# Three more landing buffers for the second half of the weight-quantising loads in a fused attention and feed-forward kernel on eight cores

## The chip, the cores and the metric

The kernel runs on the 8 cores of one Trainium2 chip. Each core does the same work on 2 of the 16 batch entries (4096 rows of 1024), and all weights are read by every core. The metric is the device time of the slowest core, in microseconds (us), lower is better.

## The reference

```python
xn = _layernorm(x, axis=-1)
x = x + attn(xn, Wq, Wk, Wv, Wr) + ffn(xn, w_gate, w_up, w_down)

def _weight_quant(w):                       # every weight becomes -1, 0 or +1, times a scale
    scale = 1.0 / jnp.clip(jnp.mean(jnp.abs(w)), 1e-05)
    wq = jnp.clip(jnp.round(w * scale), -1.0, 1.0) / scale
def attn(x, ...):
    alpha = softmax(query * SCALE);  global_query = sum_s(query * alpha)
    p = global_query * key;  beta = softmax(p * SCALE);  global_key = sum_s(p * beta)
    return query + (global_key * value) @ Wr
def ffn(x, ...):                            # bitlinear: activations to 8 bits, weights to three values
    return bitlinear(silu(bitlinear(x, w_gate)) * bitlinear(x, w_up), w_down)
```

The hidden width is 1024 and the inner width of the feed-forward part is 4096, so each of its three weights has 4 M elements.

## The kernel before, in words

Rows are worked in tiles of 128 (32 per core, 16 per batch entry). The stages follow each other:

1. `p1_batch` (twice, one batch entry each): layernorm, rounding of the activations, the Q, K and V products. The K tiles of the running batch entry are kept in `Kst`, 16 tiles of 2 KB per partition from 37.125 KB on. Pass A (`emit_passA`) sums the absolute values of the three large weights beside it.
2. `p2_tile` (16 tiles for each batch entry): K tile times the global query, softmax, and two matmuls that add up the global key. It is a chain that goes from DVE (L473, L476) to ACT (L479, L482), back to DVE (L486 to L492), to PE (L495) and DVE (L499), twice.
3. Pass B (`emit_passB`, 96 blocks, index 0 to 95): it loads 128x1024 f32 of a weight (512 KB), and turns it into three values. Blocks 0 to 31 are w_down (written back to memory), 32 to 63 w_up, 64 to 95 w_gate (both kept on chip). Six blocks are emitted behind each `p2_tile` of the second batch entry, up to block 87; the last eight come behind all of them. For each block there is a load (L540), an activation to `tstA` (L542, ACT), an activation to the target (L546, ACT) and an add (L550, DVE). `tstA` is one buffer.
4. `f1_*`, the first half of the feed-forward part, one tile after another; then `f2*`, the second half and the output.

The loads of pass B rotate over the three queues that can issue: block index modulo 3 is 0 on SP, 1 on ACT, 2 on POOL (GpSimd). Each queue issues in its order, and the ACT queue is also that of the activations. They land in `wf32`, two buffers, the block's index modulo 2. A load that is to overwrite a buffer waits for the activations that read it.

Waits are made by a small bookkeeper (`Prog.op`): a writer waits for the last writer and the readers of its buffer, and for those of every buffer that overlaps it in SBUF. Overlap is taken by allocation: all buffers of two allocations that touch are aliases of each other, whichever part they use. A tile of `wgT_sb` overlaps the scratch tiles of `p2_tile` that way, so the activation of L546 for w_gate waits for the matmuls of the `p2_tile` before it.

The first load of stage 4 is `f1A(0)`: `f_xi` (256 KB), at 37.125 KB, where `Kst` was. Behind it come 8 transposes (L617), a copy to `f_xiT` (L621) and the first matmul (L639). `f1A` is issued on SP, behind the loads of pass B there.

Of the kernel before, what the change touches and what calls it, by code (L numbers as in the profile page):

```python
# [5 lines left out]
F32 = mybir.dt.float32  # L6
BF16 = mybir.dt.bfloat16
AF = mybir.ActivationFunctionType
# [5 lines left out]
D = 1024  # L14
# [82 lines left out]
def _bpp(shape, dtype):  # L97
    n = 1
    for d in shape[1:]:
        n *= d  # L100
    return n * mybir.dt.size(dtype)


def build_nc():
    nc = bass.Bass("TRN2", target_bir_lowering=False)
    pr = Prog()
    o = pr.op
# [24 lines left out]
    def sb(name, shape, dtype, off_kb, nbuf=1):  # L132
        off = int(off_kb * KB)
        h = nc.alloc_sbuf_tensor_at(name, shape, dtype, offset=off)
        end = off + _bpp(shape, dtype)
        assert end <= int(207.8 * KB), (name, end)
        bufs = Buf(name) if nbuf == 1 else [Buf("%s%d" % (name, i)) for i in range(nbuf)]
        bl = bufs if isinstance(bufs, list) else [bufs]
        for (s0, e0, bl0) in allocs:
            if s0 < end and off < e0:  # L140
                for bb in bl:
                    for ob in bl0:
                        bb.aliases.append(ob)
                        ob.aliases.append(bb)
        allocs.append((off, end, bl))
        return h.ap(), bufs
# [13 lines left out]
    bm5, bm5_b = sb("bm5", [128, 1], F32, 19.875)  # L160
    bp5, bp5_b = sb("bp5", [128, 1], F32, 19.9375)
    wsum, wsum_b = sb("wsum", [128, 96], F32, 20.0)
    wstat, wstat_b = sb("wstat", [128, 16], F32, 20.375)
# [35 lines left out]
    wf32_t, wf32_bl = sb("wf32", [128, 2 * D], F32, 197.375, nbuf=2)  # L199
    wf32 = [wf32_t[:, i * D:(i + 1) * D] for i in range(2)]  # L200
# [5 lines left out]
    tstA, tstA_b = sb("tstA", [128, D], BF16, 205.375)  # L206
    wdst_t, wdst_bl = sb("wdst", [128, 2 * D], BF16, 69.125, nbuf=2)
    wdst = [wdst_t[:, i * D:(i + 1) * D] for i in range(2)]
    wgT_sb, wgT_sb_b = sb("wgT_sb", [128, 8 * I], BF16, 69.125)
    wuT_sb, wuT_sb_b = sb("wuT_sb", [128, 8 * I], BF16, 133.125)  # L210
    f_xi_t, f_xi_bl = sb("f_xi", [128, 2 * D], BF16, 37.125, nbuf=2)
# [45 lines left out]
      writes=[iotat_b])  # L257
    o("vector", lambda v: v.tensor_single_scalar(ident[:], iotat[:], 0.0, ALU.is_equal),
      reads=[iotat_b], writes=[ident_b])
# [14 lines left out]
    for w_hh, w_sbb, w_bb in [(wq_h, wq_sb, wq_sb_b), (wk_h, wk_sb, wk_sb_b),  # L274
                              (wv_h, wv_sb, wv_sb_b)]:
        for k in range(8):
# [3 lines left out]
                                     in_=w_hh[k * 128:(k + 1) * 128, :]))(),  # L280
              writes=[w_bb], dma=True)
# [222 lines left out]
    def p1_batch(bi, rate, drip=None):  # L504
# [3 lines left out]
        for s_ in range(NTB + 2):  # L508
# [9 lines left out]
            if drip is not None:  # L518
# [2 lines left out]
    passB = ([("wd", k) for k in range(32)] + [("wu", k) for k in range(32)]  # L521
             + [("wg", k) for k in range(24)] + [("wg", k) for k in range(24, 32)])

    def emit_passB(idx):
        nm, k = passB[idx]
        slot = idx % 2
        if nm == "wd":
            src_ = wdT_h[k * 128:(k + 1) * 128, :]
            ridx = 10
            oap, tgt_b = wdst[slot], wdst_bl[slot]  # L530
        else:
            w_hh = wgT_h if nm == "wg" else wuT_h
            src_ = w_hh[(k // 4) * 128:(k // 4 + 1) * 128, (k % 4) * D:(k % 4 + 1) * D]
            ridx = 8 if nm == "wg" else 9
            tgt = wgT_sb if nm == "wg" else wuT_sb
            tgt_b = wgT_sb_b if nm == "wg" else wuT_sb_b
            oap = tgt[:, (k // 4) * I + (k % 4) * D:(k // 4) * I + (k % 4 + 1) * D]
        o(["sync", "scalar", "gpsimd"][idx % 3],
          (lambda src_=src_, slot=slot:
           lambda s: s.dma_start(out=wf32[slot], in_=src_))(),  # L540
          writes=[wf32_bl[slot]], dma=True)
        o("scalar", (lambda slot=slot, ridx=ridx: lambda s: s.activation(  # L542
            tstA[:], wf32[slot], AF.Sign, scale=wstat[:, ridx:ridx + 1],
            bias=bm5[:, 0:1]))(),
          reads=[wf32_bl[slot], wstat_b, bm5_b], writes=[tstA_b])
        o("scalar", (lambda slot=slot, ridx=ridx, oap=oap: lambda s: s.activation(  # L546
            oap, wf32[slot], AF.Sign, scale=wstat[:, ridx:ridx + 1],
            bias=bp5[:, 0:1]))(),
          reads=[wf32_bl[slot], wstat_b, bp5_b], writes=[tgt_b])
        o("vector", (lambda oap=oap: lambda v: v.tensor_tensor(  # L550
            oap, oap, tstA[:], ALU.add))(),
          reads=[tstA_b, tgt_b], writes=[tgt_b])
        if nm == "wd":
            o("gpsimd" if idx % 2 == 0 else "scalar",
              (lambda k=k, slot=slot: lambda s: s.dma_start(
                  out=swdT_h[k * 128:(k + 1) * 128, :], in_=wdst[slot]))(),
              reads=[tgt_b], writes=[swdT_b[k]], dma=True)
# [3 lines left out]
    def drip_passB(n, limit=None):  # L561
        lim = len(passB) if limit is None else limit
        for _ in range(n):
            if pb_i[0] < lim:
                emit_passB(pb_i[0])
                pb_i[0] += 1

    p1_batch(0, 2)
    for t in range(NTB):
        p2_tile(t)  # L570
    o("vector", lambda v: v.tensor_copy(gk_s[:, 0:D], gkbc[:]),
      reads=[gkbc_b], writes=[gk_s_b])
# [5 lines left out]
    for idx in range(3):  # L578
        o("vector", (lambda idx=idx: lambda v: v.reduce_sum(
            wstat[:, idx:idx + 1], wsum[:, idx * 32:(idx + 1) * 32], axis=AX.X))(),  # L580
          reads=[wsum_b], writes=[wstat_b])
    o("tensor", lambda te: te.matmul(P7[:, 0:16], ones_f[:], wstat[:, 0:16],
                                     start=True, stop=True),
      reads=[ones_b, wstat_b], writes=[P7_b])
    o("vector", lambda v: v.tensor_scalar_mul(wstat[:, 4:7], P7[:, 0:3], 1.0 / (I * D)),
      reads=[P7_b], writes=[wstat_b])
    o("vector", lambda v: v.tensor_scalar_max(wstat[:, 4:7], wstat[:, 4:7], 1e-5),
      reads=[wstat_b], writes=[wstat_b])
    o("vector", lambda v: v.reciprocal(wstat[:, 8:11], wstat[:, 4:7]),
      reads=[wstat_b], writes=[wstat_b])  # L590
    o("vector", lambda v: v.tensor_scalar_mul(wstat[:, 12:15], wstat[:, 4:7], 0.5),
      reads=[wstat_b], writes=[wstat_b])

    for t in range(NTB, NT):
# [3 lines left out]
      reads=[gkbc_b], writes=[gk_s_b])  # L598
# [148 lines left out]
    for k in range(8):  # L747
        o("gpsimd", (lambda k=k: lambda g: g.dma_start(
            out=wr_sb[:, k * D:(k + 1) * D], in_=wr_h[k * 128:(k + 1) * 128, :]))(),
          writes=[wr_sb_b], dma=True)  # L750
    for k in range(32):
        o("sync", (lambda k=k: lambda s: s.dma_start(
            out=wdT_sb[:, k * D:(k + 1) * D], in_=swdT_h[k * 128:(k + 1) * 128, :]))(),
          reads=[swdT_b[k]], writes=[wdT_sb_b], dma=True)
    for h2 in range(2):
        def rsmm(te, h2=h2):
# [9 lines left out]
          reads=[P7_b], writes=[nrs_sb_b])  # L766
    for h2 in range(2):
# [3 lines left out]
          reads=[ones_b, nrs_sb_b], writes=[P7_b])  # L771
        o("vector", (lambda h2=h2: lambda v: v.tensor_copy(
            corr_bc[:, h2 * 512:(h2 + 1) * 512], P7[:]))(),
          reads=[P7_b], writes=[corr_bc_b])
# [154 lines left out]
```

How the kernel before makes its waits and increments, by code:

```python
            def _f(eng):  # L882
                for waits, build, sem, amt in pr.items[engname]:
                    for s_, v_ in sorted(waits.items()):
                        eng.wait_ge(semh[s_], v_)
                    inst = build(eng)
                    inst.then_inc(semh[sem], amt)
                if engname == "sync":
                    for ln in DMA_LANES["DS"]:
                        if pr.counts[ln]:
                            eng.wait_ge(semh[ln], pr.counts[ln])
```

## Time and profile before

| | |
|---|---|
| median of 2 runs | 5309.77 us (5300.53 to 5319.02) |
| the profiled execution | 5299.34 us, span of its slowest core 5297.8 us |
| spans of the eight cores | 5272.7 to 5297.8 us |
| busy of the span | DVE 59%, PE 44%, ACT 40%, POOL 1% |
| mean granted TensorE clock | 0.70 to 0.71 on all cores |

Busy shares are averages over stages. The views are all of the slowest core, in us from the start of its span. Pass B lies from about 1393 to 1903 us; the blocks that the change touches (40 to 95) lie from about 1639 us on.

### The profile page before, as it was taken

How to read it: one execution, taken by the hardware profiler on the slowest of the kernel's cores; microseconds unless marked ns; L12 is line 12 of the kernel's file. 1: busy time of each engine (PE TensorE's matmuls, PEld its weight loads, DVE VectorE, ACT ScalarE, POOL GpSimd, SP SyncE). 2: the span in 40 equal slices, each digit the busy share in tenths (PEclk: the TensorE clock that was granted, in tenths of full speed). 3: DMA queues.
4: the chain of work that ended last, by engine and by line, in shares of the span. 5: the costliest groups of instructions: out<-in, count | busy, mean ns of one | idle time of the engine just before them, and what ended most of it. 6: DMA issues, size and time to landing. Idle time of an engine off the chain costs nothing.

```text
span 5297.8 us, 37466 instructions; the slowest of 8 cores (5272.7 to 5297.8 us)
## 1 busy us (share of the span) xinstructions
PE 2325.8 (44%) x10182; PEld 1023.3 (19%) x10182; DVE 3117.3 (59%) x3457; ACT 2123.5 (40%) x2306; POOL 60.8 (1%) x117
## 2 busy tenths in 40 slices
PE   1443413334200044444444434444444307888888
PEld 0111101111100011121111212112121103444443
DVE  3777657777423347777777777777777721111111
ACT  1222212333235555556555565555655511111111
POOL 1000000000000000000000000000000000000000
PEclk9666656666555566776777777677676657888888
DMA  4222203333233310000000000000000032222221
GB/s 89 78 78 68 74 4 97 102 100 100 78 124 116 105 49 20 20 20 10 20 20 20 20 10 20 20 20 20 10 20 20 16 96 87 86 90 80 85 86 52
DMA packets 89297, 296.03 MB, mean 56 GB/s; under 512 B 10240, under 2 KB 10240, under 8 KB 80896
## 3 DMA queue, kind: packets, MB, share of 16 engines
q1 hardware_dynamic: 36864, 142.62, 7.9%
q10 hardware_dynamic: 39168, 113.26, 6.5%
q0 software_dynamic: 13056, 37.76, 2.8%
q8 instruction: 83, 1.36, 0.1%
q14 instruction: 126, 1.03, 0.1%
HBM read 209.72 MB, written 92.27 MB: 57 GB/s over the span
## 4 chain that ended last, share of the span: by engine, by line
DVE 35%; PE 28%; ACT 19%; issue 10%; DMA 7%; DVEq 1%; ACTq 1%; SPq 0%; POOL 0%; POOLq 0%
DVE fl L701 9%; ACT rA L698 9%; PE PB L639 6%; DVE lh L377 6%; PE PC L642 6%; PE PA L839 4%; PE PC L839 4%; DVE lh L374 3%; PE PB L825 3%; DVE stat L660 3%; DVE fl L707 2%; PE PT L809 2%; ACT z_hqT L813 2%; DMA wdT_sb<-swdT 2%; ACT f_g L648 2%
## 5 line engine op out<-in xcount | busy, mean ns | idle before, releaser
L639 PE MATMUL PB<-wgT_sb,f_xiT 128*128 128x512 bf16 x2048 | 868.1, 424 | 1259.0 <-ACT f_g L648 1162.4
L698 ACT ACTIVATE rA<-fl,cbias 128x1024 bf16<-128x1024 f32 x512 | 587.9, 1148 | 438.7 <-DVE fl L688 283.9
L701 DVE SCALAR_TENSOR_TENSOR fl<-rA,fl 128x1024 f32<-128x1024 bf16 x512 | 627.5, 1226 | 162.1 <-ACT rA L698 161.7
L707 DVE SCALAR_TENSOR_TENSOR fl<-rB,fl 128x1024 f32<-128x1024 bf16 x512 | 624.7, 1220 | 14.9 <-ACT rB L704 11.0
L704 ACT ACTIVATE rB<-fl,cbias 128x1024 bf16<-128x1024 f32 x512 | 586.7, 1146 | 18.0 <-DVE fl L707 16.4
L639 PEld LDWEIGHTS PB<-wgT_sb,f_xiT 128*128 128x128 bf16 x2048 | 219.3, 107 | 1582.8 <-issue 1402.4
L642 PE MATMUL PC<-wuT_sb,f_xiT 128*128 128x512 bf16 x1024 | 473.0, 462 | 0.0
L642 PE MATMUL PA<-wuT_sb,f_xiT 128*128 128x512 bf16 x1024 | 390.2, 381 | 0.0
L648 ACT ACTIVATE f_g<-PB,cgv 128x512 f32<-128x512 f32 x256 | 168.1, 680 | 549.6 <-PE PC L642 537.7
L377 DVE TENSOR_TENSOR lh<-lh,lh 128x1024 f32<-128x1024 f32 x256 | 313.7, 1225 | 28.0 <-DVE lh L374 1.8
L802 ACT COPY z_uT<-PT 128x1024 bf16<-128x1024 bf16 x32 | 32.4, 1012 | 687.9 <-PE PT L798 687.9
L495 PE MATMUL P<-p_w,p_rep 128*128 128x512 bf16 x64 | 37.4, 585 | 594.8 <-DVE p_w L492 564.6
L459 PE MATMUL P<-w_s,rep_s 128*128 128x512 bf16 x64 | 37.4, 585 | 573.9 <-DVE w_s L445 537.4
L651 DVE SCALAR_TENSOR_TENSOR f_h<-PC,cuv,f_g 128x512 f32<-128x512 f32 x128 | 96.1, 751 | 312.2 <-ACT f_g L648 312.2
L408 PE MATMUL PA<-wq_sb,xnT_s 128*128 128x512 bf16 x512 | 181.9, 442 | 172.0 <-DMA wv_sb<-wv 98.7
L849 DVE TENSOR_TENSOR z_a<-z_acc,PB 128x1024 f32<-128x1024 f32 x32 | 39.1, 1222 | 345.8 <-PE PB L825 345.8
L839 PE MATMUL PA<-wdT_sb,z_hqT 128*128 128x512 bf16 x1024 | 229.4, 386 | 0.0
L839 PE MATMUL PC<-wdT_sb,z_hqT 128*128 128x512 bf16 x1024 | 225.5, 381 | 0.0
L299 ACT ACTIVATE wabs<-wf 128x1024 bf16<-128x1024 f32 x96 | 101.5, 1057 | 285.3 <-DMA wf<-wuT 99.8
L374 DVE TENSOR_SCALAR lh<-lh 128x1024 f32<-128x1024 f32 x256 | 177.7, 694 | 28.3 <-DVE lh L377 1.4
L542 ACT ACTIVATE tstA<-wf,bm,wstat 128x1024 bf16<-128x1024 f32 x96 | 118.8, 1237 | 186.4 <-DMA wf<-wdT 79.2
L813 ACT COPY z_hqT<-PT 128x1024 bf16<-128x1024 bf16 x128 | 129.5, 1012 | 137.2 <-PE PT L809 137.2
(132 smaller groups left out, 3366.1 us busy)
## 6 DMA issues: line engine op xcount, KB each, us to landing
shqT<-f_hq SPq DMA_DIRECT2D x32, 1024.0 KB, 4.5
z_hq<-shqT SPq DMA_DIRECT2D x32, 1024.0 KB, 5.5
wf<-wgT ACTq DMA_DIRECT2D x43, 512.0 KB, 3.6
wf<-wdT ACTq DMA_DIRECT2D x43, 512.0 KB, 3.6
wf<-wuT ACTq DMA_DIRECT2D x42, 512.0 KB, 3.6
xbuf<-x SPq DMA_DIRECT2D x32, 512.0 KB, 3.7
z_acc<-sacc ACTq DMA_DIRECT2D x32, 512.0 KB, 6.5
y<-z_y SPq DMA_DIRECT2D x32, 512.0 KB, 2.6
```

The costliest lines, as they stand in the source:

```text
L374: o("vector", (lambda cc=cc: lambda v: v.tensor_scalar(lh2[:], lh1[:], cc, cc, ALU.is_ge, ALU.mult))(), reads=[lh1_b], writes=[lh2_b])
L377: o("vector", lambda v: v.tensor_tensor(lh1[:], lh1[:], lh2[:], ALU.subtract), reads=[lh2_b], writes=[lh1_b])
L408: last = te.matmul(ps[:, h * 512:(h + 1) * 512], lhsT, ws[:, k * D + h * 512:k * D + (h + 1) * 512], start=(k == 0), stop=(k == 7))
L639: last = te.matmul(gps, lhsT, wgT_sb[:, k * I + jj * 512:k * I + (jj + 1) * 512], start=(k == 0), stop=(k == 7))
L642: last = te.matmul(ups, lhsT, wuT_sb[:, k * I + jj * 512:k * I + (jj + 1) * 512], start=(k == 0), stop=(k == 7))
L648: o("scalar", (lambda t=t, jj=jj, gps=gps: lambda s: s.activation(f_g[jj % 2], gps, AF.Silu, scale=cgv[:, t:t + 1]))(), reads=[gpb, cgv_b] ...
L698: o("scalar", (lambda j=j, scale=scale: lambda s: s.activation(rA[:], fl1[:], AF.Relu, scale=scale, bias=cbias[:, j:j + 1]))(), reads=[fl1 ...
L701: o("vector", (lambda cc=cc, op1=op1: lambda v: v.scalar_tensor_tensor(fl1[:], rA[:], cc, fl1[:], ALU.min, op1))(), reads=[rA_b], writes=[ ...
L704: o("scalar", (lambda j=j, scale=scale: lambda s: s.activation(rB[:], fl2[:], AF.Relu, scale=scale, bias=cbias[:, j:j + 1]))(), reads=[fl2 ...
L707: o("vector", (lambda cc=cc, op1=op1: lambda v: v.scalar_tensor_tensor(fl2[:], rB[:], cc, fl2[:], ALU.min, op1))(), reads=[rB_b], writes=[ ...
L813: o("scalar", (lambda r=r, s2=s2: lambda s: s.copy(z_hqT[s2][:, r * 1024:(r + 1) * 1024], PT[:]))(), reads=[PT_b], writes=[z_hqT_bl[s2]])
L839: last = te.matmul(dps[:, h * 512:(h + 1) * 512], lhsT, wdT_sb[:, k * D + h * 512:k * D + (h + 1) * 512], start=(k == 0), stop=(k == 31))
```

## The change

Three more landing buffers, `wf32x`, are allocated at 37.125 KB (3 x 4 KB), on the place of the first six tiles of `Kst`, and of `f_xi`, `f_xiT` and `f_g` of the next stage. Blocks 0 to 39 of pass B go on landing in the two old buffers; blocks 40 to 95 land in the three new ones, index modulo 3. Nothing else is changed: the queues, the order of the instructions on each engine, and the number and size of all transfers and activations stay.

```diff
+    wf32x_t, wf32x_bl = sb("wf32x", [128, 3 * D], F32, 37.125, nbuf=3)
...
+    wf32a = wf32 + [wf32x_t[:, i * D:(i + 1) * D] for i in range(3)]
+    wf32a_bl = list(wf32_bl) + list(wf32x_bl)
...
         slot = idx % 2
+        lslot = idx % 2 if idx < 40 else 2 + (idx % 3)
...
         o(["sync", "scalar", "gpsimd"][idx % 3],
-          (lambda src_=src_, slot=slot:
-           lambda s: s.dma_start(out=wf32[slot], in_=src_))(),
-          writes=[wf32_bl[slot]], dma=True)
+          (lambda src_=src_, lslot=lslot:
+           lambda s: s.dma_start(out=wf32a[lslot], in_=src_))(),
+          writes=[wf32a_bl[lslot]], dma=True)
```

The two activations (L542 and L546) read `wf32a[lslot]` in the same way. By the bookkeeper's rule a load into `wf32x` also waits for the readers so far of all of `Kst` (the multiply of L473 in the `p2_tile` just emitted), and `f1A(0)` and `f1A(1)` wait for the activations that read any of the three new buffers, block 95 among them.

## Rows read from the trace of the kernel before

**Rows 1.** The page, its groups of instructions: busy us, mean ns | idle us before.
```profile
L542 ACT ACTIVATE tstA<-wf,bm,wstat 128x1024 bf16<-128x1024 f32 x96 | 118.8, 1237 | 186.4 <-DMA wf<-wdT 79.2
```

**Rows 2.** Waits of ACT from 1640 to 1903: us in total, times, longest.
```profile
ACT tstA L542 <- DMA wf<-wgT: 28.4, 16, 3.0
...
ACT tstA L542 <- DMA wf<-wuT: 6.2, 4, 1.6
```

**Rows 3.** Timeline from 1649: start us, length us, engine, line; blocks 42 to 47.
```profile
1649.68 1.22 DVE L473 TENSOR_TENSOR p_pbuf<-gqbc,Kst 128x1024 f32<-128x1024 f32 x1
...
1652.77 0.34 ACTq L540 DMA_DIRECT2D wf<-wuT  x1
...
1653.76 1.23 ACT L542 ACTIVATE tstA<-wf,bm,wstat 128x1024 bf16<-128x1024 f32 x1
...
1658.68 0.69 DVE L550 TENSOR_TENSOR wuT_sb<-wuT_sb,tstA 128x1024 bf16<-128x1024 bf16 x1
1659.47 1.24 ACT L542 ACTIVATE tstA<-wf,bm,wstat 128x1024 bf16<-128x1024 f32 x1 [3.35 <-DVE wuT_sb L550]
...
1665.99 1.24 ACT L542 ACTIVATE tstA<-wf,bm,wstat 128x1024 bf16<-128x1024 f32 x1 [0.89 <-DVE wuT_sb L550]
1666.09 0.33 ACTq L540 DMA_DIRECT2D wf<-wuT  x1
...
1668.91 0.53 POOL L540 DMA_DIRECT2D wf<-wuT  x1 [11.71 <-ACT wuT_sb L546]
1669.96 1.24 ACT L542 ACTIVATE tstA<-wf,bm,wstat 128x1024 bf16<-128x1024 f32 x1 [1.60 <-DMA wf<-wuT]
```

**Rows 4.** Timeline from 1804 and from 1899: the blocks 75 and 95.
```profile
1804.40 1.24 ACT L542 ACTIVATE tstA<-wf,bm,wstat 128x1024 bf16<-128x1024 f32 x1 [1.14 <-DMA wf<-wgT]
...
1899.50 1.24 ACT L542 ACTIVATE tstA<-wf,bm,wstat 128x1024 bf16<-128x1024 f32 x1 [1.56 <-DMA wf<-wgT]
1900.64 1.23 ACT L546 ACTIVATE wgT_sb<-wf,bp,wstat 128x1024 bf16<-128x1024 f32 x1
```

**Rows 5.** DMA issues, 1640 to 1900: x count, KB each, median us to landing.
```profile
wf<-wgT ACTq DMA_DIRECT2D x11, 512.0 KB, 3.6
wf<-wgT POOLq DMA_DIRECT2D x11, 512.0 KB, 4.2
...
wf<-wuT SPq DMA_DIRECT2D x8, 512.0 KB, 3.5
```

**Rows 6.** DMA issues from 1604 to 1606, two loads 1.4 us apart.
```profile
wf<-wuT POOLq DMA_DIRECT2D x1, 512.0 KB, 5.3
wf<-wuT SPq DMA_DIRECT2D x1, 512.0 KB, 5.4
```

**Rows 7.** DMA issues from 1764 to 1767, two loads 1.8 us apart.
```profile
wf<-wgT ACTq DMA_DIRECT2D x1, 512.0 KB, 3.7
wf<-wgT POOLq DMA_DIRECT2D x1, 512.0 KB, 5.0
```

**Rows 8.** DMA issues from 1886 to 1888, three loads within 1.0 us.
```profile
wf<-wgT SPq DMA_DIRECT2D x1, 512.0 KB, 4.5
f_xi<-sxi SPq DMA_DIRECT2D x2, 256.0 KB, 4.6
```

**Rows 9.** Timeline from 1823: block 79, its load behind a held activation.
```profile
1823.07 0.33 ACTq L540 DMA_DIRECT2D wf<-wgT  x1
...
1826.87 1.24 ACT L542 ACTIVATE tstA<-wf,bm,wstat 128x1024 bf16<-128x1024 f32 x1 [2.57 <-DMA wf<-wgT]
```

**Rows 10.** Timeline from 1887: SP's f_xi loads, and the start of stage 4.
```profile
1887.47 6.08 SPq L607 DMA_DIRECT2D f_xi<-sxi  x3
...
1892.13 1.01 PE L617 MATMUL PT<-ident,f_xi 128*128 128x128 bf16 x8 [17.10 <-DMA f_xi<-sxi]
...
1901.77 0.99 ACT L621 COPY f_xiT<-PT 128x1024 bf16<-128x1024 bf16 x1
...
1903.02 0.59 PE L639 MATMUL PB<-wgT_sb,f_xiT 128*128 128x512 bf16 x1 [9.87 <-DVE cuv L626]
```

**Rows 11.** DMA issues from 1893 to 1894, an f_xi load by itself.
```profile
f_xi<-sxi SPq DMA_DIRECT2D x1, 256.0 KB, 3.3
```

More of the change, by code:

```diff
@@ L538, in emit_passB @@
         o(["sync", "scalar", "gpsimd"][idx % 3],
-          (lambda src_=src_, slot=slot:
-           lambda s: s.dma_start(out=wf32[slot], in_=src_))(),
-          writes=[wf32_bl[slot]], dma=True)
-        o("scalar", (lambda slot=slot, ridx=ridx: lambda s: s.activation(
-            tstA[:], wf32[slot], AF.Sign, scale=wstat[:, ridx:ridx + 1],
+          (lambda src_=src_, lslot=lslot:
+           lambda s: s.dma_start(out=wf32a[lslot], in_=src_))(),
+          writes=[wf32a_bl[lslot]], dma=True)
+        o("scalar", (lambda lslot=lslot, ridx=ridx: lambda s: s.activation(
+            tstA[:], wf32a[lslot], AF.Sign, scale=wstat[:, ridx:ridx + 1],
             bias=bm5[:, 0:1]))(),
-          reads=[wf32_bl[slot], wstat_b, bm5_b], writes=[tstA_b])
-        o("scalar", (lambda slot=slot, ridx=ridx, oap=oap: lambda s: s.activation(
-            oap, wf32[slot], AF.Sign, scale=wstat[:, ridx:ridx + 1],
+          reads=[wf32a_bl[lslot], wstat_b, bm5_b], writes=[tstA_b])
+        o("scalar", (lambda lslot=lslot, ridx=ridx, oap=oap: lambda s: s.activation(
+            oap, wf32a[lslot], AF.Sign, scale=wstat[:, ridx:ridx + 1],
             bias=bp5[:, 0:1]))(),
-          reads=[wf32_bl[slot], wstat_b, bp5_b], writes=[tgt_b])
+          reads=[wf32a_bl[lslot], wstat_b, bp5_b], writes=[tgt_b])
         o("vector", (lambda oap=oap: lambda v: v.tensor_tensor(
```

## The prediction

> **What bounds the kernel now.** I read the page first: in a span of 5297.8 us, the group of L542 has the note that ACT sat idle for 186 us before it, and a load released the largest part [rows 1]. That is pass B. All else in the kernel is untouched, so the change can only act between block 40 (1639 us) and the first matmul of stage 4 (1903 us), about 264 us, 5% of the span, and on what starts from there. Behind 1903 us the chain goes on without a gap that could take up a delay: the first tile's matmuls need `f_xiT`, everything after them is a chain through one `f_h`. So a microsecond won or lost before the first matmul is one in the total.
>
> Next the waits of ACT in that stretch: 34.6 us of them end with a load, in 20 waits [rows 2]. A wait that ended with a load is not lost time as a whole, and the timeline of blocks 42 to 47 tells why [rows 3]. Without any load in the way, activations of L542 follow each other at 3.26 us (1659.47 to 1665.99 is two): 1.14 us to the next activation, 1.22 us for that, 0.1 us, 0.69 us of add, 0.1 us, since `tstA` is one buffer. A `p2_tile` adds a chain of 9.0 us (1649.68 to the add at 1658.68), under which two loads are hidden. That is the floor, and no landing buffer moves it. What can be won is only what L542 starts later than 3.26 us after the one before.
>
> Where is that? At 1669.96 it starts 3.97 us after the last, 0.71 late. This is block 46, issued by the ACT queue at 1666.09, 0.1 us after the activation of block 45 began: it stands behind block 45's two activations in that queue and so can't go earlier. Such loads land 3.6 us later [rows 5]. So the frequent stall (blocks 46, 52, 58, 64, 70, 76, 82, 91 and 94, between 0.4 and 0.7 us each) is set by the order of the ACT queue, not by a lack of buffers. The same holds for the larger stall at each w_gate group: the activation of L546 for block 78 is held by the matmul of `p2_tile`, the load of block 79 stands behind it and goes at 1823.07, and L542 starts at 1826.87, 3.8 us later [rows 9]; four of these.
>
> **The change, part by part.** Loads on SP and POOL, which may go earlier, are the only ones that gain. I looked at each start of L542 from block 40 on: six blocks not on the ACT queue start later than 3.26 us after the one before, the first is block 75 (3.52 us after 1800.88, 0.26 late), the last is block 95 (3.93 after block 94 at 1895.57, 0.67 late) [rows 4]; with 0.11, 0.25, 0.25 and 0.36 between, the sum is 1.9 us. Term one: -1.9 us. Blocks 40 to 95 gain nothing else, by the floor above.
>
> Earlier loads collide. Take T as the start of L542 for the block ahead of the ACT-issued one (1665.99 for block 45). Before, the POOL load (block 47) waited for the second activation of block 45 and went at 1668.91, 2.8 us behind the ACT load, which was nearly in [rows 3]. With three buffers it waits for block 44 instead: one period earlier, 1665.65, which is 0.4 us ahead of the ACT load at 1666.09. Both are then in flight at once, and the ACT one is exposed. What two together cost, the trace shows from below at 1.0 us: a 512 KB load with 2 x 256 KB issued 0.6 and 1.0 us behind it took 4.5 [rows 8] where such loads on SP take 3.5 [rows 5]. From above it is 1.9: two loads 1.4 us apart took 5.3 and 5.4 [rows 6], but there two 256 KB stores ran as well. Where the gap was 1.8 us the first paid 0.0 and the second, against POOL's median of 4.2, 0.8 [rows 5, 7]. Here the gap is 0.4 us, but POOL's load goes first and the cost may be shared, so I take 1.2, inside 1.0 to 1.9. Zero is possible too if the POOL load, being first, pays all of it, since it has 3 us to spare. Nine blocks (those listed above) by 1.2 is +10.8 us (bounds 0 and +17.1).
>
> By the Trainium skill, "DMA: Bandwidth & Descriptors", section "Issuing engines are not separate DMA queues", loads from different queues run on the same 16 engines and interleave. With that page's limit for a core of about 358 GB/s a second 512 KB is an estimate of 1.46 us, and nine would be 13.2 us in place of 10.8; the rows of this case give the 1.0 to 1.9 that I use.
>
> At the four w_gate groups, the load behind the held activation now has SP's next load 1.3 us behind it instead of POOL's 1.8 us behind. I put 0.3 us on each (0 by [rows 7], 0.5 by half of the 1.0 of [rows 8]): +1.2 us. Block 88's load, on ACT too, lies under the last `p2_tile` and gets POOL's block 89 beside it: nothing, or 1 us if its cover is gone.
>
> New waits. SP's load for the first block of a group now waits for L473 of the `p2_tile` in front, since `wf32x` aliases all of `Kst`. It goes at 1.3 us after L473's start, with POOL's third block's load 0.5 us behind it, so it lands near 1.3 + 4.5 = 5.8, and L542 starts at about 6.0 instead of 4.08 (1653.76). Its second activation then ends at 8.4, and the add stands at 9.0 anyway [rows 3]. So the chain of `p2_tile` hides it; without it the cost would be 1.9. What is queued behind it is ACT's own load of the second block (1652.77 before, 3.1 after L473): it now can't go until L542 of the first has its data, at 6.1, lands at 9.7 and is needed at 9.79. That is the tightest cover in the change: 0.1 us a group, four groups while w_up runs, +0.4 (bounds 0 and 4 x 1.0). In the w_gate groups L546 is held to 8.4 anyway.
>
> The end. Before, `f_xi` was loaded at 1887.47 and transposed at 1892.13, hidden by the last blocks [rows 10]. Now the SP queue waits for the second activation of block 95, which ends at 1901.87 [rows 4]. Issue 1901.95, landing 3.6 later (3.3 alone [rows 11], 4.6 among others [rows 8]; the second `f_xi` is beside it), transposes at 1905.7 for 1.0, 0.3 to the copy, and 1.25 from the start of the copy to the matmul (1901.77 to 1903.02) [rows 10]: 1908.3 in place of 1903.02. +5.3 us, bounds 5.0 and 6.3. This is the surest term.
>
> Sum: -1.9 + 10.8 + 1.2 + 0.4 + 5.3 = +15.8 us. On the profiled execution of 5299.3 that is 5315.1. The median shown is 10.4 above that execution, and the three executions shown spread from 5299.3 to 5319.0 with a mean of 5306.3; I add to the mean: 5322 us.
>
> **Rivals.** *The landings don't collide* (25%). POOL's load takes the whole price in its slack, or the DMA engines have room for both. Then +5.3 - 1.9 and about 1 of the small terms: +4, 5311 us. For it: the first of two loads paid nothing at 1.8 us. Against: at 1.4 both paid.
>
> *All stalls for loads go* (10%). L542's 34.6 us of waits for loads between 1640 and 1903 (28.4 and 6.2), in 20 waits [rows 2], hold 0.89 us each of the handshake with DVE: 16.8 us remain. With the end's +5.3 that is -11.5, 5295 us. It needs the ACT-issued loads to go earlier, and their place in the queue is not changed. The Trainium skill, "Perfetto Trace Analysis", section "Optimization Strategy", says that the same gap repeating over a stretch can mean too few buffers; by that rule this rival would be the forecast, and here the trace disagrees, as the repeated gap begins with an issue that waited for nothing.
>
> *Slower, by the wait on `Kst`* (5%, and 1% by over 2%). If SP's load behind L473 lands after 5.4 us (as in [rows 6]), L542 starts at 6.9 and the ACT load behind it lands at 12.4, against 9.79: 2.6 us for each of the 10 groups, +26 on the +16, 5348 us. It decides a slowdown of 2% (106 us) only from 9 us a group, more than any load of the trace takes.
>
> **Range and chances.** The collision as summed has 60%, by itself 5312 to 5332 (0.5 to 1.9 us a block and a few us between executions). From the second rival's 5311 with that spread below to part of the third: 5302 to 5338. Two per cent is about what a measurement of this kernel can tell from no change: within it 98%, faster 1%, slower 1%.
>
> **What would show it.** The first L639 at 1903 + 16, thus near 1919 us. SP's `f_xi` issue within 0.1 us behind the last L546, and 6 us from there to the matmul. Landings of ACT-issued `wf` loads in the stretch at 4.5 to 5 instead of 3.6, with a POOL issue 0.4 us before; L542's spacing there near 5.1 us. Only SP and POOL blocks at 3.26. ACT-issued landings still at 3.6 would prove the second term wrong, and ACT-issued blocks starting at 3.26 the whole reading.

## The result, and the profile after

The changed kernel takes 5320.9 us in the median of 43 executions, against 5289.1 us in the median of 42 of the kernel before. The ratio is 1.0042, with a 95% interval of 1.0029 to 1.0054: 22 us slower, between 15 and 29. The means, 5316.3 and 5294.3, are 22 apart as well; the medians are 31.8 apart, and the lowest of each, 5297.6 and 5281.7, 15.9. The times of each kernel form two groups, before 30 of 42 up to 5294.2 us (median 5287.6) and changed 20 of 43 up to 5308.3 (median 5301.2), the others at least 6 and 11 us above these, and in both profiles below one pair of cores is longer than the other six in the last stage, which the change doesn't touch. The causes are read below from stages, as means over all eight cores of one profiled execution of each kernel, and not from spans.

In the changed kernel L542 is L547, L546 is L551, the add L550 is L555, the loads of L540 are L545, L473 is L474, and L639 is L644. The views of the profile after are of core 2; those of before were of core 3.

The waits of ACT, from 1646 to 1920 us (blocks 40 to 95): us in total, times, longest. They answer to [rows 2].
```profile
ACT tstA L547 <- DMA wf32x<-wgT: 36.5, 15, 4.1
...
ACT tstA L547 <- DMA wf32x<-wuT: 14.2, 8, 3.4
```
With three buffers instead of two, ACT waits longer for loads: 50.7 us in 23 waits, against 34.6 in 20.

The timeline around block 46 shows where. It answers to [rows 3].
```profile
1670.25 1.22 ACT L551 ACTIVATE wuT_sb<-wf32x,bp,wstat 128x1024 bf16<-128x1024 f32 x1
...
1672.03 0.53 POOL L545 DMA_DIRECT2D wf32x<-wuT  x1 [13.66 <-ACT wuT_sb L551]
1672.37 1.24 ACT L547 ACTIVATE tstA<-wf32x,bm,wstat 128x1024 bf16<-128x1024 f32 x1 [0.89 <-DVE wuT_sb L555]
1672.41 0.34 ACTq L545 DMA_DIRECT2D wf32x<-wuT  x1
...
1677.42 1.24 ACT L547 ACTIVATE tstA<-wf32x,bm,wstat 128x1024 bf16<-128x1024 f32 x1 [2.69 <-DMA wf32x<-wuT]
```
POOL's load (block 47) goes 0.38 us ahead of ACT's (block 46), where before it went 2.8 us behind it. Its landing and that of the ACT load, in the DMA issues from 1671 to 1673 us (us to landing at the end):
```profile
wf32x<-wuT POOLq DMA_DIRECT2D x1, 512.0 KB, 4.4
wf32x<-wuT ACTq DMA_DIRECT2D x1, 512.0 KB, 4.8
```
ACT's load landed in 3.6 us before; now it takes 4.8, and L547 of block 46 starts 5.05 us after that of block 45, not 3.97. Over the nine ACT-issued blocks and all cores the landing went from 3.7 us to 5.0, with POOL's load 0.38 us ahead in each.

The end of pass B answers to [rows 4, 10].
```profile
1917.27 1.23 ACT L551 ACTIVATE wgT_sb<-wf32x,bp,wstat 128x1024 bf16<-128x1024 f32 x1
1918.58 4.14 SPq L612 DMA_DIRECT2D f_xi<-sxi  x3
...
1921.30 1.01 PE L622 MATMUL PT<-ident,f_xi 128*128 128x128 bf16 x8 [31.93 <-DMA f_xi<-sxi]
1922.40 1.01 ACT L626 COPY f_xiT<-PT 128x1024 bf16<-128x1024 bf16 x1 [3.90 <-PE PT L622]
...
1923.67 0.59 PE L644 MATMUL PB<-wgT_sb,f_xiT 128*128 128x512 bf16 x1 [1.36 <-ACT f_xiT L626]
```
SP issues `f_xi` 0.08 us after the last activation ends (1918.50), and everything from there to the first matmul lies open: 5.17 us, against 1.15 before.

The account by stage, means over the eight cores. Pass B is counted from the start of its first add to the start of its last, the gap from there to the start of the first matmul of stage 4, and the last stage from its first matmul with `wr_sb` (L825, now L830):

| us | before | changed | difference |
|---|---|---|---|
| first add of pass B | 1406.6 | 1407.8 | +1.2 |
| pass B, first to last add | 496.4 | 506.7 | +10.3 |
| last add to first matmul | 1.05 | 5.06 | +4.0 |
| first matmul | 1904.1 | 1919.6 | +15.5 |
| from there to the first matmul with `wr_sb` | 2512.5 | 2513.4 | +0.9 |
| rest of the span | 865.2 | 867.5 | +2.3 |
| span | 5281.8 | 5300.5 | +18.7 |

The change's own part is 14.3 us (pass B and the gap). The medians of the two lower groups of times, 13.6 us apart, agree with it. The first row precedes anything that it touches, and the 2.3 us of the last stage are two cores of eight (2 and 3: 886 us, against 860 to 862 on the other six; before, the same two had 875 and 879). The slowest core is one of these two in both profiles, so the span of the slowest core shows more than the change itself costs:
```profile
core 1: 5292.5 us, clock 0.704
core 2: 5324.3 us, clock 0.703
```

Pass B by its own terms, in us, from the start-to-start times of the activation to `tstA` (L542, L547), means over eight cores. A group is the six blocks emitted behind one `p2_tile`:

| | before | changed | difference |
|---|---|---|---|
| the nine ACT-issued blocks (46, 52, 58, 64, 70, 76, 82, 91, 94), each | 4.04 | 5.25 | 9 x 1.21 = +10.9 |
| first two blocks of four groups, w_up | 51.4 | 51.8 | +0.4 |
| first two blocks of four groups, w_gate | 62.6 | 62.3 | -0.3 |
| blocks 88 and 89 | 13.9 | 14.9 | +1.0 |
| all others from block 41, above 3.26 | 2.05 | 0.36 | -1.7 |

They add up to +10.3.

### The profile page after: what moved, and what is told of

Same layout as the page of the kernel before. It is cut to its first block, busy times and chain, and to the rows that moved or that the text cites. A ratio compares the mean times of both kernels' runs of the same rounds, so it can differ in the third digit from the quotient of the medians.

```text
span 5324.3 us, 37250 instructions; the slowest of 8 cores (5289.0 to 5324.3 us)
## 1 busy us (share of the span) xinstructions
PE 2307.3 (43%) x9998; PEld 1025.5 (19%) x10182; DVE 3115.5 (59%) x3457; ACT 2124.0 (40%) x2306; POOL 60.9 (1%) x117
## 4 chain that ended last, share of the span: by engine, by line
DVE 34%; PE 27%; ACT 19%; issue 10%; DMA 8%; DVEq 1%; ACTq 0%; SPq 0%; POOL 0%; another core or an unknown queue 0%; POOLq 0%
ACT rA L703 10%; DVE fl L706 10%; PE PB L644 6%; DVE lh L378 6%; PE PC L647 6%; PE PA L844 4%; PE PC L844 4%; DVE lh L375 3%; PE PB L830 3%; DVE stat L665 3%; PE PT L814 2%; ACT z_hqT L818 2%; DMA wdT_sb<-swdT 2%; ACT f_g L653 2%; DMA wf<-wdT 1%
## 5 line engine op out<-in xcount | busy, mean ns | idle before, releaser
L644 PE MATMUL PB<-wgT_sb,f_xiT 128*128 128x512 bf16 x1962 | 831.4, 424 | 1236.1 <-ACT f_g L653 1162.3
L644 PEld LDWEIGHTS PB<-wgT_sb,f_xiT 128*128 128x128 bf16 x2048 | 218.7, 107 | 1573.0 <-issue 1389.3
L647 PE MATMUL PA<-wuT_sb,f_xiT 128*128 128x512 bf16 x1024 | 389.5, 380 | 18.1 <-DVE f_h L656 15.8
L409 PE MATMUL PB<-wk_sb,xnT_s 128*128 128x512 bf16 x509 | 178.8, 437 | 0.5 <-issue 0.4
```

The lines of the kernel that those rows point to most:

```text
L409: last = te.matmul(ps[:, h * 512:(h + 1) * 512], lhsT, ws[:, k * D + h * 512:k * D + (h + 1) * 512], start=(k == 0), stop=(k == 7))
L644: last = te.matmul(gps, lhsT, wgT_sb[:, k * I + jj * 512:k * I + (jj + 1) * 512], start=(k == 0), stop=(k == 7))
L647: last = te.matmul(ups, lhsT, wuT_sb[:, k * I + jj * 512:k * I + (jj + 1) * 512], start=(k == 0), stop=(k == 7))
```

## The experiments

Stage times below are again means over the eight cores of one profiled execution, and the views are of the slowest core of each run unless it says otherwise. Changes of some 10 us are 0.2% of the time, and the ratios of the times to the kernel before can't tell them: 0.9986 (0.9930 to 1.0042) for the first run, 0.9975 (0.9918 to 1.0032) for three buffers with the loads ahead, 0.9960 (0.9896 to 1.0024) for the same with two. The run with nine waits was executed once. So these are judged by their stages.

**Undo the collision, first try.** Every POOL-issued load from block 44 on waits, besides, for the second activation two blocks back, as two buffers had made it wait.

```diff
+          reads=[late[idx - 2]] if (idx >= 42 and idx % 3 == 2) else [],
           writes=[wf32a_bl[lslot]], dma=True)
```
(`late[i]` is a mark that the second activation of block i writes.)

> The changed kernel, but each POOL-issued load from block 44 on also waits for the second activation of the block two before it, as with two buffers; all other loads keep the third buffer. Pass B (first L550-add to last add, mean over the cores) took 496.4 us before and 506.7 changed. Theory (the POOL load, now early, collides with the exposed ACT-issued load): ACT-issued loads land in 3.6 us again instead of 4.8, L542 follows at 3.9 instead of 5.1 us, pass B goes back to 495 to 497 us. Rival (the waits on Kst or the extra traffic in general cost the time): pass B stays at 505 us or more. In both the first matmul stays 5 us behind the last add.

The nine blocks came down to 3.91 us on average, 12.1 us in all, but pass B took 503.9 us, not 495 to 497. So neither side of the expectation was met as a whole. The rest went into new stalls, the larger part of them, 7.8 us, at the third block of each group (and block 92), which POOL issues: its load now goes only when the second activation of the group's first block ends, 0.5 us behind SP's load, and in the w_gate groups these two loads land in 6.7 and 6.9 us in the mean, so that the third block has to wait for its load. A smaller part, 3.2 us, is at the second block of the w_gate groups. In this kernel the activations are L551 and L555, the loads L548; the timeline around block 73, whose first activation is the one at 1805.58:
```profile
1798.39 0.33 ACTq L548 DMA_DIRECT2D wf32x<-wgT  x1
1799.69 0.33 SPq L548 DMA_DIRECT2D wf32x<-wgT  x1
...
1800.22 0.53 POOL L548 DMA_DIRECT2D wf32x<-wgT  x1 [17.05 <-ACT wgT_sb L555]
1805.58 1.24 ACT L551 ACTIVATE tstA<-wf32x,bm,wstat 128x1024 bf16<-128x1024 f32 x1 [5.97 <-DMA wf32x<-wgT]
```
and the landings of these three in the DMA issues from 1798 to 1803 us:
```profile
wf32x<-wgT ACTq DMA_DIRECT2D x1, 512.0 KB, 7.0
wf32x<-wgT SPq DMA_DIRECT2D x1, 512.0 KB, 7.1
wf32x<-wgT POOLq DMA_DIRECT2D x1, 512.0 KB, 7.7
```
The added wait let SP and POOL go together when that activation (in the w_gate groups the one that a matmul of `p2_tile` holds) ended, 1.3 and 1.8 us behind ACT's load. On this core all three take 7.0 to 7.7 us. That is the worst case for the ACT load: of the 32 such loads (four groups, eight cores) 27 landed in 3.5 to 4.3 us, and five, on cores 3 and 5, in 5.2 to 7.0. The same three loads on core 2, in its DMA issues from 1797 to 1800 us:
```profile
wf32x<-wgT ACTq DMA_DIRECT2D x1, 512.0 KB, 3.7
wf32x<-wgT SPq DMA_DIRECT2D x1, 512.0 KB, 7.2
wf32x<-wgT POOLq DMA_DIRECT2D x1, 512.0 KB, 6.9
```
So loads close together are again slower, but here it is the two that go last that always pay. Why the ACT load pays too on two of the cores stays open. The run showed that I had to be choosier about where to add the wait.

**Undo the collision at the nine blocks only.** The same wait on the POOL loads of blocks 47, 53, 59, 65, 71, 77, 83, 92 and 95.

```diff
+          reads=[late[idx - 2]] if idx in (47, 53, 59, 65, 71, 77, 83, 92, 95) else [],
```

> The changed kernel, with the added wait (for the second activation of the block two before) only on the nine POOL-issued loads that go out beside an exposed ACT-issued load: blocks 47, 53, 59, 65, 71, 77, 83, 92 and 95. The wait on every POOL load, in the run before this one, mended the nine blocks (3.7 us from start to start) but made new stalls at the second and third block of each group, since it released POOL and SP together behind the held activation. Theory (collision alone): the nine ACT-issued blocks at 3.7 to 4.0 us, all else as in the changed kernel, pass B 495 to 498 us against 506.7. Rival (the loads collide somewhere else instead): 501 us or more.

The nine blocks took 3.90 us each, 12.2 us less in all; 1.2 us came back at block 92, whose own load is one of those held, and about 1 at others. Pass B took 498.3 us; the w_down part in it, which no version up to here touches, was 1.2 us longer than before (199.8 against 198.6). From the last w_down add on, the table reads 297.9 us before, 308.3 changed, 298.5 here. The timeline around block 52 in this kernel (1696.46 is its load; the activation at 1696.41 is that of block 51):
```profile
1696.41 1.24 ACT L551 ACTIVATE tstA<-wf32x,bm,wstat 128x1024 bf16<-128x1024 f32 x1 [0.89 <-DVE wuT_sb L559]
1696.46 0.34 ACTq L548 DMA_DIRECT2D wf32x<-wuT  x1
...
1699.34 0.53 POOL L548 DMA_DIRECT2D wf32x<-wuT  x1 [16.92 <-ACT wuT_sb L555]
```
POOL's load is again 2.9 us behind. Nine waits, which by themselves can only delay something, made this part of pass B 9.8 us shorter, and the gap at its end stayed (5.2 us). That the early POOL load costs the 10 us, and neither the alias with `Kst` nor the third buffer in general, is shown by this. Pass B was 0.3 us above the 498 I gave as the upper end, within what the untouched part moved.

**Undo the overlap with `f_xi`.** `f_xi`, `f_xiT` and `f_g` go to 53.125 KB and on, `f_h` to 37.125 KB.

```diff
-    f_xi_t, f_xi_bl = sb("f_xi", [128, 2 * D], BF16, 37.125, nbuf=2)
+    f_xi_t, f_xi_bl = sb("f_xi", [128, 2 * D], BF16, 53.125, nbuf=2)
...
-    f_h, f_h_b = sb("f_h", [128, I], F32, 49.125)
+    f_h, f_h_b = sb("f_h", [128, I], F32, 37.125)
```

> The changed kernel with f_xi, f_xiT and f_g moved to 53.125 KB and f_h to 37.125 KB, so that the first load of the feed-forward stage no longer overlaps the new buffers. Theory (the end costs 4 us only by that overlap): the gap from the last add of pass B to the first L644-matmul falls from 5.05 us (mean of the cores) to 1.1, pass B stays at 506 to 508 us, the span falls by 4 us. Rival (the load is late for another reason, as its place in the SP queue): the gap stays above 3 us.

The gap from the last add to the first matmul is 1.04 us on average, and `f_xi` is transposed well before the last activations, in the timeline of this kernel:
```profile
1901.19 1.01 PE L622 MATMUL PT<-ident,f_xi 128*128 128x128 bf16 x8 [14.75 <-DMA f_xi<-sxi]
...
1915.19 1.22 ACT L551 ACTIVATE wgT_sb<-wf32x,bp,wstat 128x1024 bf16<-128x1024 f32 x1
```
Pass B is 507.3 us, as expected. So the 4.0 us are the overlap, and nothing else. The ratio of the times (1.0017, interval 0.9970 to 1.0064) is too wide to see 4 us, and the spans can't show it either, since cores 0 and 1 took 90 us more in the last stage of this profile; the verdict is from the gap.

**Move the loads one block ahead in the program, with three buffers.** The load of block n+1 is emitted ahead of the two activations of block n, from block 41 on.

```diff
+        if idx < 40:
+            passB_load(idx)
+        elif idx == 40:
+            passB_load(idx)
+            passB_load(idx + 1)
+        elif idx + 1 < len(passB):
+            passB_load(idx + 1)
```
`passB_load(i)` is the load of block i, taken out of `emit_passB` unchanged; the lines stand where it was.

> The changed kernel with each load from block 41 on emitted one block earlier, ahead of the two activations of the block before it, on all queues. Theory (three buffers fail because the ACT-issued load stands behind the activations in its queue): the waits of L547 for loads vanish from block 41 on, except under the p2_tile chain, pass B falls from 506.7 to 478 to 484 us, some 15 us under the kernel before, collisions or not, since an ACT-issued load then has over 6 us. Rival (the engines or the memory limit the loads): ACT-issued blocks still start more than 4 us after the one before, pass B above 495 us.

Pass B took 481.0 us, as the theory had it. With the gap at the end still there (5.1 us), the first matmul comes 11.6 us earlier than in the kernel before. The waits of ACT in this kernel from 1652 to 1895 us (the activations are L570 and L574 here) are all there are, and no load is among them:
```profile
ACT stat L480 <- DVE stat L477: 31.4, 9, 3.8
ACT tstA L570 <- DVE wuT_sb L578: 27.6, 20, 3.4
ACT tstA L570 <- DVE wgT_sb L578: 23.6, 26, 1.2
ACT wgT_sb L574 <- PE P L496: 15.4, 5, 3.1
```
The nine blocks start 3.26 us after the one before, on every core (3.25 to 3.27). The loads of different queues are still under way together, but none has fewer than 6 us to come.

**The same with two buffers.** The edit is the same, on the kernel before.

> The kernel before, two buffers, with each load from block 41 on emitted one block earlier, as in the run beside it. Theory (order, not buffers): nearly the same gain without the third buffer, as the ACT-issued load can go when the second activation of two blocks back ends, 0.9 us earlier than now, where 0.6 to 0.7 us are exposed: pass B 496.4 to about 481 us, first matmul 1.1 us behind the last add, total 15 us under the kernel before. Rival (buffers are needed too): ACT-issued blocks still start 3.6 us or more after the one before, pass B 490 us or more.

Pass B took 489.6 us, far nearer to the rival's 490 than to the theory's 481: 6.9 us less than before, and 8.5 more than with three buffers. The ACT-issued nine are down to 3.41 us, below the rival's 3.6, but now other blocks wait (7.6 us in all above 3.26, against 2.1 before and 0.4 with three buffers), nearly all of them issued by POOL. A POOL load that waits for the buffer two blocks back goes 2.9 us after that block's first activation starts; at the floor its own activation is due at 6.5, which leaves 3.6 us, and it lands in about 4.0. The stalls of the nine blocks had given it the rest. So my theory "order, not buffers" was half right: the order alone gives 7 us, the third buffer alone takes 10, and both together give 15.4.

**All loads of pass B one block ahead.** From block 1 on, first on the kernel before (two buffers), then with the third buffer from block 40 and `f_xi` moved.

> The kernel before, two buffers, every load of pass B emitted one block earlier, from block 1 on. Theory (order): in the w_down part the loads on ACT and POOL stand behind the stores of the block before, which wait for its add, so the part takes 198.6 us where the spacing of 3.26 us and the p2_tile chain allow about 140; it falls to 135 to 155 us, pass B from 496.5 to 425 to 450 us, the span by 45 to 70 us (about 1%). Rival (loads and stores together fill the DMA engines, or the two buffers bind): the w_down part stays above 180 us.

> The changed kernel (third buffer from block 40 on) with every load of pass B emitted one block earlier and f_xi moved off the new buffers. Theory: the w_down part as in the run beside it, the rest without any wait for a load, 8 to 9 us better than with two buffers, first matmul 1.0 us behind the last add: pass B 415 to 440 us, the span 55 to 85 us under the kernel before. Rival: three buffers bring nothing over two once the order is right, both runs within 3 us in pass B.

In the w_down part of the kernel before, the stores alternate between the queues of ACT and POOL, so a load on one of these can stand behind a store of the block before, and this behind its add. The timeline of before, blocks 9 and 10:
```profile
1457.52 0.69 DVE L550 TENSOR_TENSOR wdst<-wdst,tstA 128x1024 bf16<-128x1024 bf16 x1 [2.57 <-ACT wdst L546]
1458.29 0.33 ACTq L555 DMA_DIRECT2D swdT<-wdst  x1
1458.70 0.40 ACTq L540 DMA_DIRECT2D wf<-wdT  x1
1462.48 1.24 ACT L542 ACTIVATE tstA<-wf,bm,wstat 128x1024 bf16<-128x1024 f32 x1 [5.06 <-DMA wf<-wdT]
```
With all loads ahead and two buffers, the waits of ACT for w_down loads fall from 79.2 us [rows 1] to 29.1, in its waits from 1393 to 1606 us:
```profile
ACT tstA L564 <- DMA wf<-wdT: 29.1, 11, 5.2
```
| us, mean of the cores | before | all ahead, two buffers | all ahead, third buffer, `f_xi` moved |
|---|---|---|---|
| w_down part | 198.6 | 155.1 | 153.9 |
| rest of pass B | 297.9 | 291.7 | 281.4 |
| pass B | 496.4 | 446.8 | 435.2 |
| ratio of the times to before | 1 | 0.989 (0.982 to 0.997) | 0.984 (0.978 to 0.990) |

Both beat both kernels; the second takes 61 us off pass B. The ratios are of 6 executions against 11 and contain the last stage, so the worth is read from pass B. The w_down part came out at the upper end of what I had expected with two buffers, pass B inside both ranges. The spans are 48 us under before with two buffers, as a mean of the cores, and 49 with three, less than the 55 I gave. Without the two cores of each profile whose last stage is longest (39 us longer with three buffers) they are 50 and 59 us under. The third buffer is worth 10.3 us in the rest of pass B once the loads stand right; the rival's 3 us did not hold.

## Why the prediction was right, point by point

The forecast was 5322 us in a range of 5302 to 5338, and +15.8 us; measured were 5320.9 us, and 14.3 us in the stages (22 us, interval 15 to 29, in the ratio). Its base was too high: I took the mean of three executions, 5306, and the median of before turned out to be 5289. The medians differ by 31.8 us, 16 more than the sum; so that the time is met to 1 us is luck: the base was 17 too high, and the median of the changed kernel fell into its upper group of times, while that of before lies in its lower one; the sum has nothing of that. The changed kernel's lower group has its median at 5301.2, just under the range. The difference of 15.8 us is what was argued, and its terms went so:

- **The floor of 3.26 us, and the ACT load's place in its queue**: right. The run with loads one block ahead and three buffers has every such block at 3.26.
- **Gain of the six SP and POOL blocks**, -1.9: measured -1.7.
- **Collision at nine blocks**, +10.8 by 1.2 us each: measured 1.21 each, +10.9. POOL's load was 0.38 us ahead, forecast 0.4. Nine waits took it away. The mechanism was argued; that 1.2, a choice between 1.0 and 1.9 from two unlike cases, was met to 0.01 is luck.
- **The held activation in the w_gate groups**, +1.2: wrong in size, -0.3. SP's load 1.3 us behind instead of POOL's 1.8 took nothing from ACT's load; in the changed kernel the one at 1836.79 still brought its activation at 1840.44, 3.65 us later, and the four such loads landed in 3.7 us on average over the cores, as before. Two loads at that distance leave the first alone. With a third one beside them, in the first experiment, the first mostly kept its 3.5 to 4.3 us too, but not in 5 of 32 cases.
- **Block 88**, "nothing, or 1 us if its cover is gone": +1.0. There was no cover before either: its load went at 1869.79 and its activation started at 1873.51. With POOL's load of block 89 now 1.2 us ahead of it, it landed in 5.3 us instead of 3.7; that cost 1.6 us, and block 89 gave 0.6 back.
- **The wait on `Kst`**, +0.4 in the w_up groups: +0.4 as forecast. The first block's activation starts 5.2 us after L474 begins (1661.29 against 1656.07), not at 4.1 as before nor at the forecast 6.0, since SP's load landed in 3.8 us and not 4.5; the chain of `p2_tile` hides it.
- **The end**, +5.3 with bounds 5.0 to 6.3: wrong in size, +4.0, below the lower bound. The mechanism was right at each step. The mis-sized step is the landing of `f_xi`, 0.9 us too long; the two short steps behind it, from landing to transposes and from these to the copy, were 0.3 too long together. I had the 3.3 us of a load alone in [rows 11] and took 3.6 with its twin beside it. With no other traffic on the core the pair took 2.7, in the DMA issues of 1918 to 1920 us:
```profile
f_xi<-sxi SPq DMA_DIRECT2D x2, 256.0 KB, 2.7
```
  The one in [rows 11] was not alone: ACT's 512 KB load of block 94 had gone out 1.5 us ahead of it, and its last part was still under way. I called the quietest row of that tile a load by itself without looking for what ran beside it.

The two errors, -1.5 and -1.3 us, and the +1.0 of block 88, leave -1.8 us against the sum; 15.8 less that is 14.0, and the measured 14.3 agrees.

Of the rivals, "the landings don't collide" (+4 us) fell with the nine landings of 5.0 us; "all stalls for loads go" fell with ACT's 50.7 us of waits. The Trainium skill, "Perfetto Trace Analysis", section "Optimization Strategy", takes a gap that repeats for a possible lack of buffers. Here it was not one as the program stood, but its buffer did pay, 8.5 us, as soon as the loads could use it. "Slower, by the wait on `Kst`" needed landings of 5.4 us behind L474; SP's there took 3.5 to 4.6 us, 3.9 on average.

What stays open is the last stage. On one pair of cores it took 14 to 90 us more in five of the nine profiles (before, changed, `f_xi` moved, and the two with all loads ahead), with the same instructions, and in a sixth (three buffers, loads ahead) one pair took 15 us more in the stage before it. It is there with and without the change. More of the changed kernel's times lie in its upper group, 23 of 43 against 12 of 42, and that is most of the way from 14 us in the stages to 22 in the ratio. Whether the change has a part in it was not tried.

## What to carry to other kernels

Before adding a landing buffer, find out for each exposed load what its issue waits for: if it waited for its place in an engine's queue and not for a buffer, a further buffer can't help it, and the loads that the buffer frees can run into it. Emit such loads ahead of the compute that shares their queue first, and add the buffer then; here, in pass B, the order alone gave 7 us, the buffer alone cost 10 and both gave 15. And where a new buffer overlaps something of the next stage, look at that stage's first load: it gives up its head start.

## What the runs showed of the hardware that I had not expected

A 512 KB load that takes 3.6 to 3.7 us by itself takes 5.0 (mean of nine blocks and eight cores) when another went 0.38 us ahead of it, and that one takes 4.5 to 5.2; a second load 1.3 us behind leaves the first at 3.7. Of three loads within 1.8 us, in the w_gate groups of the first experiment, the two last landed in 5.3 to 7.7 us and the first in 3.5 to 4.3, except on two of eight cores. A 256 KB pair with no other load on its core takes 2.7 us, while the quietest single one beside other loads took 3.3.
